# A six-layer windowed attention inside a four-block network, its attention halves run two behind instead of one

## The diff under test

Attention runs two halves behind the scores in place of one. Half u now transposes the probabilities of u-2, between the q projection and the k projection, and attends u-2 right behind its own scores; k and v are projected one behind the other. `PR` gets a third buffer. On ACT, DVE and POOL the order in the loop changes with it. In the tail two more chunks of Wo stand in the attention block, between the last transposes and the last `attend`s, and two fewer at the head of the feed-forward block. The semaphores of the value rows are split by tile parity. No arithmetic is added or removed. The loop of PE:

```diff
                             turn_ready(u, 1)
                             if more:
                                 project(n + 1, i, 0)
-                                project(n + 1, i, 1, scores_may_start(u))
+                            if u >= 2:
+                                turn_probs(u - 2, 0)
+                                turn_probs(u - 2, 1)
+                            if more:
+                                project(n + 1, i, 1)
+                                project(n + 1, i, 2, scores_may_start(u))
                             else:
                                 attention_out(0, i, scores_may_start(u))
                             scores(u)
-                            if u:
-                                turn_probs(u - 1, 0)
-                                turn_probs(u - 1, 1)
-                            if more:
-                                project(n + 1, i, 2)
-                            if u:
-                                attend(u - 1)
+                            if u >= 2:
+                                attend(u - 2)
+                        turn_probs(HALVES - 2, 0)
+                        turn_probs(HALVES - 2, 1)
                         attention_out(1, 0)
+                        attend(HALVES - 2)
+                        attention_out(1, 1)
                         turn_probs(HALVES - 1, 0)
                         turn_probs(HALVES - 1, 1)
+                        attention_out(2, 0)
                         attend(HALVES - 1)
```

The loop of ACT:

```diff
+                            if newer:
+                                value((u - 1) // 2 + 1, (u - 1) % 2)
                             turned_query(u)
                             turned_key(u)
-                            if u and (u - 1) // 2 < TILES - 1:
-                                value((u - 1) // 2 + 1, (u - 1) % 2)
+                            if newer:
+                                norms((u - 1) // 2 + 1, (u - 1) % 2)
+                            if u >= 3:
+                                out(u - 3)
                             if more:
                                 square(n + 1, i, 0)
-                            if u and (u - 1) // 2 < TILES - 1:
-                                norms((u - 1) // 2 + 1, (u - 1) % 2)
+                            if u:
+                                exp(u - 1)
+                            if u >= 2:
+                                turned_probs(u - 2, 0)
+                                turned_probs(u - 2, 1)
                             if more:
                                 square(n + 1, i, 1)
-                            if u:
-                                turned_probs(u - 1, 0)
-                                turned_probs(u - 1, 1)
-                            exp(u)
-                            if u:
-                                out(u - 1)
```

The loop of DVE:

```diff
                             if more:
                                 rotate(n + 1, i, 0)
-                            shift(u)
+                            if u:
+                                row_sums(u - 1)
                             if more:
                                 rotate(n + 1, i, 1)
-                            elif i:
-                                add_attention(0, 0)
-                                add_attention(0, 1)
-                            row_sums(u)
-                            if more:
                                 sums(n + 1, i)
+                            else:
+                                add_attention(0, i)
+                            shift(u)
+                        row_sums(HALVES - 1)
+                        add_attention(1, 0)
+                        add_attention(1, 1)
```

The loop of POOL:

```diff
+                            m = (u - 1) // 2 + 1
+                            if u and m < TILES:
+                                for x in range(2):
+                                    scale(m, (u - 1) % 2, x)
+                            if n < TILES - 1:
+                                pair(n + 1, i, 0)
                             if u:
                                 scale_probs(u - 1)
-                                m = (u - 1) // 2 + 1
-                                if m < TILES:
-                                    for x in range(2):
-                                        scale(m, (u - 1) % 2, x)
                             if n < TILES - 1:
-                                for x in range(2):
-                                    pair(n + 1, i, x)
+                                pair(n + 1, i, 1)
```

More of the change, by code:

```diff
@@ L1582, in stage_local_transformer @@
     ))
-    s.own_rows, s.next_rows = ([sem(f"loc_{n}{i}") for i in range(2)] for n in ("own_rows", "next_rows"))
+    s.own_rows, s.next_rows = ([[sem(f"loc_{n}{i}{y}") for y in range(2)] for i in range(2)] for n in ("own_rows", "next_rows"))
     OT = k.BIG[:, :].rearrange("p (c t) -> p c t", c=CH)
@@ L1655, in stage_local_transformer @@
                 NM = sa(f"locnm_{layer}", [P, 2, 8])
-                PR = sa(f"locpr_{layer}", [P, 2, 8, P])
+                PR = sa(f"locpr_{layer}", [P, 3, 8, P])
                 RS = sa(f"locrs_{layer}", [P, 2, 8])
@@ L1667, in ready_turn, with own_count, next_count @@
                 def ready_turn(u, x):
-                    return 4 * HALVES * layer + (4 * u - 2 if u else 0) + x
+                    return 4 * HALVES * layer + (4 * u - 4 if u >= 2 else 2 * u) + x
                 def probs_turn(u, x):
-                    return 4 * HALVES * layer + (4 * u + 4 if u < HALVES - 1 else 4 * u + 2) + x
+                    return 4 * HALVES * layer + (4 * u + 6 if u < HALVES - 2 else 2 * HALVES + 2 * u) + x
+                def own_count(n):
+                    return 16 * (TILES // 2 * layer + n // 2)
+                def next_count(n):
+                    return 16 * ((TILES // 2 - n % 2) * layer + n // 2)
                 def heads(x):
@@ L1726, in turn_probs @@
                             pe.wait_ge(s.probs, 2 * HALVES * layer + 2 * u + x + 1)
-                            turn(probs_turn(u, x), x, False, PR[:, u % 2, 4 * x:4 * x + 4, :].rearrange("p h j -> p (h j)"), gate)
+                            turn(probs_turn(u, x), x, False, PR[:, u % 3, 4 * x:4 * x + 4, :].rearrange("p h j -> p (h j)"), gate)
                         def scores_may_start(u):
@@ L1759, in attend @@
                                 pe.wait_ge(s.out, HALVES * layer + u - 1)
[L1760 removed]
+                            pe.wait_ge(s.own_rows[i][n % 2], own_count(n) + 16)
                             if n:
[L1762 removed]
+                                pe.wait_ge(s.next_rows[i][1 - n % 2], next_count(n - 1) + 16)
                             for t in range(4):
@@ L1850, in exp @@
                             act.wait_ge(s.shifted, HALVES * layer + u + 1)
-                            act.activation(PR[:, u % 2, :, :], PR[:, u % 2, :, :], ACT.Exp).then_inc(s.exps, 1)
+                            act.activation(PR[:, u % 3, :, :], PR[:, u % 3, :, :], ACT.Exp).then_inc(s.exps, 1)
                         def value(n, i):
@@ L2070, in _, with attention_out @@
                     def _(pe):
-                        def attention_out(g, first=0):
-                            for c in range(first, KD):
-                                pe.wait_ge(s.x1, KD * (n0 + g) + c + 1)
-                                for j in range(CH):
-                                    mm = pe.matmul(PS[:, c, :], WO[:, j, c * P:(c + 1) * P], OT[:, j, g * G:(g + 1) * G],
-                                                   start=j == 0, stop=j == CH - 1)
-                                mm.then_inc(s.wo_in_psum, 1)
+                        def attention_out(g, c):
+                            pe.wait_ge(s.x1, KD * (n0 + g) + c + 1)
+                            for j in range(CH):
+                                mm = pe.matmul(PS[:, c, :], WO[:, j, c * P:(c + 1) * P], OT[:, j, g * G:(g + 1) * G],
+                                               start=j == 0, stop=j == CH - 1)
+                            mm.then_inc(s.wo_in_psum, 1)
                         def mean(g):
@@ L2195, in _, with add_attention @@
                     def _(dve):
-                        def add_attention(g):
-                            for c in range(KD):
-                                x = k.X[:, c, tokens(g)]
-                                dve.wait_ge(s.wo_in_psum, KD * (n0 + g) + c + 1)
-                                dve.tensor_tensor(x, x, PS[:, c, :], ALU.add).then_inc(s.x1, 1)
+                        def add_attention(g, c):
+                            x = k.X[:, c, tokens(g)]
+                            dve.wait_ge(s.wo_in_psum, KD * (n0 + g) + c + 1)
+                            dve.tensor_tensor(x, x, PS[:, c, :], ALU.add).then_inc(s.x1, 1)
                         def centre(g):
```

42 lines of the change are left out of this document (23 added, 19 removed).

## What the kernel has to compute

```
for i in range(DEPTH):                                   # DEPTH = 6
    x = attn_layer(shift_tokens(x), Wqkv[i], q_scale[i], k_scale[i], Wo[i]) + x
    x = ffn_layer(shift_tokens(x), ln_g[i], ln_b[i], W1[i], b1[i], W2[i], b2[i]) + x

def attn_layer(x, Wqkv, qs, ksc, Wo):                    # 16 heads of 64
    q, k, v = split(x @ Wqkv)
    q = rotary(l2norm(q) * qs); k = rotary(l2norm(k) * ksc)
    sim = where(mask, -max, q @ k.T * 8)                 # windows of 64, own and previous one
    return (softmax(sim) @ v) @ Wo

def ffn_layer(x, g, bln, W1, b1, W2, b2):
    xn = layernorm(x) * g + bln
    a, gate = split(xn @ W1 + b1)
    return a * gelu(gate) @ W2 + b2
```

## The kernel as it stood

| what | value |
|---|---|
| median of 3 runs | 4250.97 us (4242.65 to 4258.53) |
| span of the profiled execution | 4257.0 us |
| PE busy | 3863.2 us, 91% |
| DVE, ACT, POOL busy | 58%, 47%, 38% |

### Its profile

The page is one execution under the profiler, slowest core; times in us unless marked ns, Lnnn a source line. Parts: engine busy times, 40 slices in busy tenths (PEclk is TensorE's granted clock), DMA queues, the critical chain, the costliest instruction groups (busy, mean ns, idle before and its releaser), DMA issues. The chain is left out here.

```text
span 4257.0 us, 68864 instructions
## 1 busy us (share of the span) xinstructions
PE 3863.2 (91%) x26887; PEld 2079.8 (49%) x26887; DVE 2486.2 (58%) x3451; ACT 1981.1 (47%) x3526; POOL 1636.8 (38%) x1428
## 2 busy tenths in 40 slices
PE   6769976889999999999999999999999999998755
PEld 4433433545544555445544555445554455545423
DVE  4564555578823886258842788238862588424533
ACT  3455543556632664336632566326643366323412
POOL 0520321066611664136630566117641366300035
PEclk9989987999999999999999999999999999998877
DMA  4000000121110111011120111101110111100396
GB/s 148 1 23 21 0 1 11 45 56 29 27 62 17 29 29 52 26 25 29 29 68 0 35 29 27 61 17 29 29 55 23 25 29 30 47 0 11 102 280 187
DMA packets 95680, 185.74 MB, mean 44 GB/s; under 512 B 14088, under 2 KB 46592, under 8 KB 94336
## 3 DMA queue, kind: packets, MB, share of 16 engines
q1 hardware_dynamic: 87152, 169.28, 13.6%
q0 software_dynamic: 6144, 9.44, 1.2%
q10 hardware_dynamic: 2064, 2.62, 0.2%
HBM read 112.45 MB, written 20.09 MB: 31 GB/s over the span
## 5 line engine op out<-in xcount | busy, mean ns | idle before, releaser
L1707 PE MATMUL PS<-locw,X 128*128 128x512 f32 x2304 | 1065.6, 599 | 32.1 <-PEq L133 13.1
L1977 POOL TENSOR_TENSOR locm<-locm 128x512 f32<-128x512 f32 x384 | 489.2, 1274 | 891.1 <-DVE locm L1913 890.6
L1707 PEld LDWEIGHTS PS<-locw,X 128*128 128x128 f32 x2304 | 394.9, 190 | 444.0 <-issue 312.9
L2096 PE MATMUL PS<-locxn,locw 128*128 128x512 f32 x960 | 429.6, 605 | 20.0 <-DVE loch L2220 20.0
L1983 POOL TENSOR_TENSOR locm<-locm,locrn 128x512 f32<-128x512 f32 x384 | 392.2, 1042 | 129.3 <-ACT locrn L1826 129.3
L1990 POOL TENSOR_TENSOR locpr<-locpr,locrs 128x512 f32<-128x512 f32 x384 | 391.0, 1039 | 128.8 <-DVE locrs L1942 109.0
L1929 DVE TENSOR_REDUCE locnm<-PS 128x8 f32<-128x1024 f32 x192 | 235.1, 1225 | 269.9 <-PE PS L1749 269.9
L1847 ACT ACTIVATE locpt<-PS 128x512 f32<-128x512 f32 x384 | 208.7, 596 | 326.3 <-PE PS L1717 326.3
L2220 DVE SCALAR_TENSOR_TENSOR loch<-PS,locvec,locgl 128x512 f32<-128x512 f32 x144 | 106.7, 748 | 356.4 <-PE PS L2096 266.7
L1816 ACT ACTIVATE locsq<-PS 128x512 f32<-128x512 f32 x384 | 229.9, 599 | 179.2 <-PE PS L1707 179.2
L2096 PEld LDWEIGHTS PS<-locxn,locw 128*128 128x128 f32 x960 | 183.8, 194 | 263.1 <-issue 233.1
(11 more groups left out here) (330 smaller groups left out, 6399.5 us busy)
## 6 DMA issues: line engine op xcount, KB each, us to landing
locve<-locva SPq DMA_DIRECT2D x372, 128.0 KB, 2.2
locw<-in_L2f_wqkv SPq DMA_DIRECT2D x36, 512.0 KB, 9.4
BIG<-in_L3f_gu SPq DMA_DIRECT2D x16, 768.0 KB, 9.5
moe_sums<-none SPq DMA_DIRECT2D x2, 4352.0 KB, 24.0
locw<-in_L2f_w SPq DMA_DIRECT2D x6, 1386.0 KB
BIG<-moe_sums SPq DMA_DIRECT2D x16, 512.0 KB, 9.5
moewp<-in_L3f_gu SPq DMA_DIRECT2D x10, 768.0 KB, 13.3
loctab<-in_L2f_tabs SPq DMA_DIRECT2D x6, 1024.0 KB, 12.1
```

What stands on the lines that cost most here:

```text
L1707: mm = pe.matmul(PS[:, o % 2, :], k.X[:, j, at - j:at - j + P], W[:, j, col:col + G], start=j == 0, stop=j == KD - 1)
L1977: pool.tensor_tensor(M1[:, j, :], M1[:, j, :], M2[:, x, :], ALU.add).then_inc(s.paired, 1)
L2096: mm = pe.matmul(PS[:, 4 + 2 * (m % 2) + half, :], W1[:, c, at:at + P], XNL[:, g % 2, c, :], start=c == 0, stop=c == KD - 1)
```

## Forecast, written ahead of the run

PE was taken to bound the kernel, busy 9.55 of 9.55 us in a middle half. Terms 34.8 + 6 - 3 = 38 us less took the span from 4257.0 to 4219, the median to 4213 us; range 4190 to 4240.

## On the chip

The edit saved 1.1% of the run time.

| | before | changed |
|---|---|---|
| median | 4250.71 us (4242.65 to 4258.53, 4 runs) | 4209.68 us (4203.48 to 4214.19, 4 runs) |
| span of the profiled execution | 4257.0 us | 4201.6 us |

The ratio is 0.9892 [0.9874, 0.9911]: 1.1% faster, 41 us by the medians, where 4213 (38 less) had been predicted. The two spans differ by 55.4, more than the medians do: the span of before lies beside the slowest of its four runs (4258.53), and that of the changed kernel belongs to its fastest (4203.48).

The account below looks back on a forecast made before the run.

Parts of the forecast that it names:

- The middle halves: Halves in mid-layer: 9.35 us on PE in place of 9.55, 174 halves x 0.20, 34.8 us less.
- A busy PE is not a streaming PE: Middle halves: each change of tile shape costs PE about 0.09 before and 0.05 behind; one fewer saves 0.15 per half.
- The one step without a row: Scores to attend on PE, shown by no row: priced like scores to transposes, giving a half of 9.35.
- The copy of v: ACT copies v first, so the k projection no longer waits for it: 0.05 less per middle half.
- The cover of the v projection: Middle halves: q's rotation is done 0.4 us before the v projection needs its bank.
- The tail: End of a layer: waits of 2.5 us go, new waits of 1.5 come; net 1.0 per layer, 6 us less.
- The start of a layer: Halves 0 and 1: v projection waits 0.5 for q's rotation, old 1.02 wait stays; 3 us more, between 0 and 9.
- The feed-forward head at nothing: Head of the feed-forward block: layer norm loses two Wo chunks of cover, keeps three; costed at nothing, at most 3.
- The slower rival: Loop through DVE and POOL, 8.8 us, becomes the bound if 0.75 more stands in it: 4300; chance 0.10 with other waits.
- The partial gain: Middle halves: scores to attend costs double or v projection waits 0.1 to 0.15; half 9.45 to 9.50, 4234; chance 0.12.
- the free change: Middle halves: scores to attend costs nothing on PE; half 9.21, 62 us less, 4189; chance 0.08.
- only the order: PE has no idle time in the middle, so only the ends move: 3 us less, 4248; chance 0.06.

Follow-up runs that it names:

- The kernel with the split chunk: Changed kernel with the first Wo chunk of a layer's last two halves split around the probabilities' transposes; 4206.15 us, ratio 0.9875.

## Looking back

### Why the prediction was right

The middle halves carry the forecast (34.8 of its 38 us) and came out as summed. That the medians agree to 3 us is in part luck: the runs of one kernel lie 11 to 16 us apart, and the spans, forecast 4219 and measured 4201.6, agree less well. The forecast put the median 6.0 below its profile, and in the changed kernel it lies 8.1 above. The parts are held against the blocks instead.

**A busy PE is not a streaming PE: right.** One change of shape fewer is worth 0.15: 9.50 with PE's old order and 9.35 with the new one, and 9.63 when the fourth change is put back. The one step without a row, scores to attend, came out at the value taken from scores to transposes (1.22 from the start of the scores to attend, and 1.22 to the transposes in the earlier trace rows). The Trainium skill, "TensorEngine Tiling (Array Packing)", section Key Properties, says that a change of the tiling mode drains the engine; the traces agree in that each pair of modes seen here has its price, and none is free; what the engine does in that time no record shows.

**The copy of v: right**, 0.05 per half, shown on its own by moving one call in the kernel before.

**The cover of the v projection: right.** 0.4 forecast, 0.42 measured.

**The tail: right in kind, 0.24 per layer too good.** The waits of 0.74 are gone. What was said to be late next is there, in the timeline of PE of the changed kernel, twice per layer:

```profile
1150.47 1.09 PE L1723 MATMUL PS<-ident,locm 128*128 128x128 f32 x8
1151.91 1.39 PE L1723 MATMUL PS<-ident,locpr 128*128 128x128 f32 x8 [0.34 <-ACT locqt L1844]
1153.14 7.03 PE L1784 MATMUL PS<-BIG,locwo 128*128 128x512 f32 x16
```

Start to start the first set takes 1.44 in place of 0.93 and the second 1.23 in place of 0.87: 0.51 and 0.36, where 0.43 and 0.34 had been forecast. That is 1.74 for the two halves, not 1.5, and the kernel with the split chunk gave back 1.72 of it.

**The start of a layer: the term that was mis-sized.** I put 0.5 per layer as a cost, since the old wait of 1.02 would "stay in one place or another". The timeline of PE, third layer of the changed kernel:

```profile
1843.97 5.42 PE L1713 MATMUL PS<-locw,X 128*128 128x512 f32 x12 [0.39 <-DVE locm L1930]
1849.68 1.98 PE L1713 MATMUL PS<-locw,X 128*128 128x512 f32 x4 [0.29 <-DVE locm L1930]
...
1856.34 1.99 PE L1713 MATMUL PS<-locw,X 128*128 128x512 f32 x4 [0.37 <-DVE locm L1930]
...
1864.29 1.98 PE L1713 MATMUL PS<-locw,X 128*128 128x512 f32 x4 [0.29 <-DVE locm L1930]
```

Before, three stalls stood there, 0.39, 0.29 and the 1.02, together 1.70; now four, together 1.34. The new waits of 0.37 and 0.29 are the ones forecast (0.5), but the old one went. Its cause was DVE's order. The old wait was that of half 1's q projection (1379.97) for the rotation of k, and DVE did that rotation behind the maximum and the subtraction of half 0, which wait for the scores:

```profile
1376.24 1.23 DVE L1929 TENSOR_REDUCE locnm<-PS 128x8 f32<-128x1024 f32 x1 [0.97 <-PE PS L1749]
1377.50 1.22 DVE L1933 TENSOR_TENSOR locpr<-PS,locnm 128x1024 f32<-128x1024 f32 x1
...
1379.24 0.68 DVE L1913 TENSOR_TENSOR locm<-PS,loctab 128x512 f32<-128x512 f32 x1
```

In the changed kernel both rotations stand ahead of the maximum. The kernel with PE's old order and DVE's new one bears this out: the wait of 1.02 is gone from its second half too, though there one of 0.85 for the subtraction comes a half later. 0.36 saved in place of 0.5 lost is 5 us over six layers.

By layer: the halves that project and turn probabilities are 28, not the 29 of the forecast, since the second half of a layer now turns none; at 0.204 each (9.553 and 9.349 as means over them) they give 5.7; tail 2.5 - 1.74 = 0.8; start 0.36; together 6.9 of the 7.25 measured. The two tail halves also have one change of shape fewer each, which could be the 0.3 that is left and which I haven't measured apart. Forecast 6.3 per layer, 38 in all; measured 41.8 in the blocks.

**The feed-forward head at nothing: right.** The blocks lost the 13.74 forecast and 0.8 more each on average. Two of them ran at the full clock throughout, the first layer's before and the second layer's after:

```profile
1197.12:1358.88 161.76, 156.67 (x368) 67.30 (x369) 39.27 (x58) 42.26 (x57) 13.85 (x9) 1.00 0.11 40
```

```profile
1691.90:1839.90 148.00, 142.93 (x336) 61.21 (x337) 37.91 (x56) 42.16 (x57) 13.78 (x9) 1.00 0.12 44
```

They differ by 13.76, the moved work alone, so the 0.8 is where stretches at the lower clock fall; whether the change moved those or the runs differ by chance is not shown.

**The slower rival: its step failed.** The guard is held off by POOL for 0.93 (below) and the maximum starts behind it, as forecast, and I had called 0.75 more in the loop enough to make it the bound. 1.04 and 2.08 more changed nothing. The cover was mis-sized too, about 1.0 in place of 0.5: the loop's steps do not stand next to each other on ACT, where the exponential (start 1013.61) waits 0.79 behind the end of the subtraction (1012.83) while ACT does the store of the output and the square, and the row sum waits another 0.30 behind a rotation on DVE. But 2.08 is twice that cover, so the link itself is what failed. The timeline of POOL and DVE in the half of the changed kernel shows what it waits for:

```profile
1009.13 1.27 POOL L1996 TENSOR_TENSOR locm<-locm 128x512 f32<-128x512 f32 x1
```

```profile
1009.50 0.93 DVE L1941 TENSOR_TENSOR locss<-locss,loctiny 128x16 f32<-128x16 f32 x1
1010.36 1.21 DVE L1946 TENSOR_REDUCE locnm<-PS 128x8 f32<-128x1024 f32 x1
```

The guard ends with the pair (1010.40) here only because the pair happens to be running when it comes. The Trainium skill, "SBUF — State Buffer", section SBUF: two separate sides, says that whichever of the two instructions starts first has the shared port pair for the whole instruction. The runs agree: the guard is held for one instruction (0.93, and 0.70 with two more queued) and not for those behind it. A lock held for one instruction is no place in a queue, and the rival had turned it into one.

**Rivals that fell too.** The partial gain (half 9.45 to 9.50) and the free change (9.21) are out by the period of 9.35; "only the order" by the block, 7.25 less.

### What to carry to other kernels

When the bounding engine is busy all the time, read its pieces start to start, and compare the same piece next to different neighbours: what the neighbour adds is time that a reordering can give back, here 0.15 of 9.55 for one change of tile shape fewer. Before you extend a queue position into a loop of waits, ask whether each link is a semaphore or only two instructions that happened to meet. And when you take cover away from a wait, look at the in-order queue of the engine that serves it: the wait was 0.74 or 2.57 by the place of one exponential, and the 1.02 at the start of a layer went by the place of one rotation.

### What the runs showed of the hardware that I had not expected

- Going from small tiles, or out of a stall, into a 512-column fp32 matmul costs 0.10 beyond the late start: the second record starts 0.53 behind the first in place of 0.43. Into transposes of 128 columns it costs less, 0.05 (eight of them take 0.93 behind small tiles and 0.87 behind full ones).
- A DVE instruction held off by a POOL instruction gets in between two POOL instructions that stand back to back (0.70 long with two more of 1.02 queued, 0.17 on an idle POOL).
- A weight load that waits up to 0.6 for a semaphore cost the matmul stream only 0.05, and that 0.05 showed as no gap at all on PE.
- Removing a wait of 1.83 per layer gave back 20 us where it adds up to 11: with the wait of 2.57, four of six tails had a granted clock of 0.83 to 0.91 over their last 20 us, with 0.74 none (1.00).
